# Products without use in the score stage of a criss-cross attention, on TensorE

## What was changed

`keep_warm` issues products of all-ones weights (`ones_b`) with the mask `below`, read four times over: 128 x 128 weights in bf16, 512 columns each, into the whole of a bank. `line_scores(k)` calls it for every line group but the first, four times in the row stage (k from 1 to 5) and once in the column stage (k from 6 to 11), into the bank that the scores of k then overwrite. In the row stage the wait for the operands (`qk_ready`) moves behind these products; in the column stage the wait for `qkc_ready` stays ahead of the first group.

```diff
+                def keep_warm(b, times):
+                    for _ in range(times):
+                        nc.tensor.matmul(b[:], ones_b[:], below[:].rearrange("p (o c) -> p o c", o=1).broadcast_to([P, 4, P]),
+                                         start=True, stop=True)
+
-                def line_scores(k):
+                def line_scores(k, ready=None):
...
                     if k >= 4:
                         pe.wait_ge(maxed, i * NJ + k - 3)
+                    if k >= 1:
+                        keep_warm(bank[k % 4], 4 if k < NCH else 1)
+                    if ready is not None:
+                        pe.wait_ge(qk_ready, i * NCH + ready)
                     for l in range(PAIRS):
...
-                        pe.wait_ge(qk_ready, i * NCH + n)
-                        line_scores(n - 1)
-                pe.wait_ge(qk_ready, i * NCH + NCH)
-                line_scores(NCH - 1)
+                        line_scores(n - 1, n)
+                line_scores(NCH - 1, NCH)
                 pe.wait_ge(qkc_ready, i * NCH + NCH)
                 for k in range(NCH, NJ):
                     line_scores(k)
```

## The computation

```python
def _L0_conv_ref(x, Wq, bq, Wk, bk, Wv, bv, gamma):
    q = jnp.einsum('bchw,oc->bohw', x, Wq) + bq[None, :, None, None]
    k = jnp.einsum('bchw,oc->bohw', x, Wk) + bk[None, :, None, None]
    v = jnp.einsum('bchw,oc->bohw', x, Wv) + bv[None, :, None, None]
    h = x.shape[2]
    energy_H = jnp.einsum('bchw,bcjw->bhwj', q, k)
    energy_W = jnp.einsum('bchw,bchj->bhwj', q, k)
    att = jax.nn.softmax(jnp.concatenate([energy_H, energy_W], axis=-1), axis=-1)
    ...
x = x + _L0_conv_ref(_ln_c(x), ...)
t = _to_tokens(x)
t = t + _L0_ffn_ref(_ln_t(t), ...)
```

## Where the time went without the edit

| what | value |
|---|---|
| median of three runs | 1590.64 us (1589.55 to 1592.96) |
| profiled execution: time, span | 1594.26 us, 1592.5 us |
| mean granted TensorE clock | 0.874 |
| TensorE products busy | 1250.9 us, 79% |
| VectorE busy | 876.6 us, 55% |
| ScalarE busy | 649.9 us, 41% |
| GpSimd busy | 682.9 us, 43% |

### Profiler output for the unedited kernel

The page is one execution under the profiler, slowest core; times in us unless marked ns, Lnnn a source line. Parts: engine busy times, 40 slices in busy tenths (PEclk is TensorE's granted clock), DMA queues, the critical chain, the costliest instruction groups (busy, mean ns, idle before and its releaser), DMA issues. The chain is left out here.

```text
span 1592.5 us, 28072 instructions
## 1 busy us (share of the span) xinstructions
PE 1250.9 (79%) x9604; PEld 1091.9 (69%) x9605; DVE 876.6 (55%) x2584; ACT 649.9 (41%) x1299; POOL 682.9 (43%) x674
## 2 busy tenths in 40 slices
PE   3479789879869969969978978790299788898880
PEld 3377678678659759749758767660299787887880
DVE  4505864864765664873774586554155455555461
ACT  0442544444355165155254254310155454554440
POOL 5010107207306404603601710715377777777773
PEclk9679979969969969978987987985599999999995
DMA  4996103103203112112211300622477899999986
GB/s 169 424 379 277 60 10 131 74 3 128 83 4 113 42 62 88 65 62 71 82 60 41 114 1 14 181 66 74 171 229 226 325 323 340 360 358 369 350 311 239
DMA packets 67264, 257.86 MB, mean 162 GB/s; under 512 B 15296, under 2 KB 19744, under 8 KB 61728
## 3 DMA queue, kind: packets, MB, share of 16 engines
q1 hardware_dynamic: 28464, 114.04, 21.1%
q0 software_dynamic: 31776, 123.45, 20.0%
q10 hardware_dynamic: 6912, 18.88, 3.0%
HBM read 113.51 MB, written 142.66 MB: 161 GB/s over the span
## 5 line engine op out<-in xcount | busy, mean ns | idle before, releaser
L359 POOL DMA_INDIRECT slots_dram<-x2t,slot x288 | 285.1, 990 | 550.1 <-DVE slot L875 464.7
L1131 POOL DMA_INDIRECT y_dram<-ybuf,y_to x320 | 320.4, 1001 | 118.9 <-issue 62.8
L1167 PE MATMUL bank<-three_at,hT 128*128 x640 | 170.0, 389 | 41.4 <-DVE ybuf L1264 41.3
L1264 DVE SCALAR_TENSOR_TENSOR ybuf<-bank,weight,pages_in 128x256 f32<-128x256 f32 x320 | 144.2, 480 | 73.9 <-PE bank L1167 73.9
L594 PE MATMUL bank<-PT,XT 96*128 96x96 f32 x1536 | 183.4, 274 | 0.1
L594 PEld LDWEIGHTS bank<-PT,XT 96*128 96x128 f32 x1536 | 177.8, 192 | 0.8 <-issue 0.3
L1157 PEld LDWEIGHTS bank<-xT,key 128*128 128x128 f32 x1280 | 170.7, 194 | 8.6 <-ACT xT L1196 0.2
L1157 PE MATMUL bank<-xT,key 128*128 128x128 f32 x1280 | 171.4, 278 | 0.0
L1167 PEld LDWEIGHTS bank<-three_at,hT 128*128 128x128 f32 x640 | 109.5, 193 | 58.0 <-issue 48.1
L701 ACT COPY XT<-bank 96x512 f32<-96x512 f32 x192 | 104.3, 589 | 91.0 <-PE bank L582 90.8
L433 PE MATMUL bank<-Z,wvT 128*128 128x384 f32 x384 | 134.7, 500 | 8.4 <-DVE X L785 6.9
(11 more groups left out here) (176 smaller groups left out, 2108.3 us busy)
## 6 DMA issues: line engine op xcount, KB each, us to landing
slots_dram<-x2t POOLq DMA_DIRECT2D x18, 2340.0 KB, 29.8
pages_in<-slots_dram SPq DMA_DIRECT2D x80, 520.0 KB, 5.5
y_in<-y_dram SPq DMA_DIRECT2D x48, 768.0 KB, 7.2
out_dram<-o_out ACTq DMA_DIRECT2D x48, 384.0 KB, 7.7
three_at<-in_x SPq DMA_DIRECT2D x4, 2304.0 KB, 9.0
X<-in_x SPq DMA_DIRECT2D x4, 2304.0 KB, 8.4
R<-rsum_row SPq DMA_DIRECT2D x8, 1152.0 KB, 6.8
y_dram<-ybuf,y_to POOLq DMA_INDIRECT x320, 5.1
```

The lines of the kernel that those rows point to most:

```text
L359: nc.gpsimd.indirect_dma_start(out=slots_d, out_offset=bass.IndirectOffsetOnAxis(ap=slot[:, t, k:k + 1], axis=0), in_=x2t[:, t, :], in_off ...
L1131: nc.gpsimd.indirect_dma_start(out=y_d, out_offset=bass.IndirectOffsetOnAxis(ap=y_to[:, u % UN:u % UN + 1], axis=0), in_=ybuf[:, u % UN, : ...
L1167: nc.tensor.matmul(bank[4 + (2 * k + h) % 4][:, 0:C], hT[:, k % XP, h, :], vals_sb[:, bass.ds(es[h], 1), :], start=True, stop=True).then_i ...
L1264: stt(ybuf[:, u % UN, :], bank[4 + u % 4][:, 0:C], weight[:, r, u % PG:u % PG + 1], pages_in[:, r, u % PG, 0:C], ALU.mult, ALU.add).then_i ...
```

## A guess before measuring

TensorE at the low clock was taken to bound the column stage: 2.6 us more, less 0.64 us, 2.0 us an image, 16 us over eight, or 8 us if the clock rises; between them 1600 us, range 1584 to 1609.

## Measured

Change in run time: +0.76%.

The kernel with the change took 1603.91 us, median of four runs (1601.32 to 1610.14), against 1591.8 us for the kernel before on the same chip (1589.55 to 1594.72): ratio 1.0076, 95% interval 1.0054 to 1.0098. It is slower, by 0.8%. The profiled execution took 1602.97 us, with a span of 1601.1 us against 1592.5 us.

A forecast was written before the change was run, and what follows sets the result against it.

The forecast's parts named there:

- The gap: Before the column stage: four products, about 0.85 us, barely fill TensorE's wait for the column operands, so the clock falls.
- The step that failed: Column stage: dense work might raise the clock before the stage ends, leaving about 1 us an image, 8 us.
- a clock that stays low: Column stage: six groups at 1.11 us cost 2.6 us more, less 0.64 us: 2.0 us an image, 16 us over eight.
- one that rises again: Column stage: the clock rises before the stage ends, leaving a loss of about 1 us an image, 8 us.
- The cost of a column product: Column stage: each added product of 512 columns costs 0.43 us at the low clock, a group 1.11 us.
- 0.64 us an image: Row stage: 20 products in waits keep the projection at 1.49 us and remove VectorE's wait of 0.64 us.
- The way to the other side: Column stage: the clock holds, VectorE paces, 1.6 us an image come back, 1578 us; faster overall given 0.25.
- about 0.6 us a group: Column stage: VectorE's pace for the groups if the clock holds, about 0.6 us each.
- the 0.21 us: TensorE: estimated cost of one added product of 512 columns at the high clock, 0.21 us.

## Review

### Why the prediction was right, and which step of it missed

The change made the kernel slower, as forecast: 1603.91 us against a forecast of 1600 us, in the range of 1584 to 1609 us. The main cause is the six products in front of the column scores, which stand on the path of every image while TensorE's clock is at 0.50 (1.2 GHz). With them the column stage takes 6.40 to 6.48 us an image, against 4.24 to 4.33 us before at the same clock. With these six alone, without the 20 products of the row stage, the kernel took 1607.54 us; with the 20 row products alone it took 1590.05 us, against 1591.34 us for the kernel before in the same comparison.

- **The gap stays open, and the clock falls in it.** The forecast said that four products behind the fifth scores would not fill the stretch in which TensorE waits for the column operands. The trace shows the clock at 1.00 until the sixth scores in images 2 to 8, and at 0.50 in the column stage of all eight. With that stretch filled by 14 further products, and the six of the column stage left out, the clock held through the column stage, which then took 3.05 us, and the kernel 1574.2 us. With the six left out and the stretch not filled, the column stage stayed at 0.50 to 0.52 and the kernel took 1590.05 us. So the idle stretch is what sets the low clock there, and this was shown, not only argued.
- **The step that failed: the clock was given a chance to return before the stage ends.** The forecast had about 16 us for a clock that stays low and 8 us for one that rises again, and took a value nearer the second. The clock returned in none of the eight images, though TensorE was busy for up to 5.90 of the stage's 6.48 us. The Trainium skill, page "TensorE: Matmul & The Clock Gate", in its part 1, "The HAM clock gate", states that "the default state is throttled, and activity releases the throttle". The trace agrees where further products fill the idle stretch and the clock holds (0.96 to 1.00 in the column stage); in the column stage of the change the work released nothing while it lasted, and here the measurement decides. The trace of the kernel before already spoke against an early return: behind the turning of the maxima TensorE was busy for 10.16 of 10.20 us, and the clock stayed at 0.50 (stretch, length, busy time of products, weight loads, VectorE, ScalarE and GpSimd, granted clock, DMA share, GB/s):

```profile
714.80:719.00 4.20, 4.16 (x26) 4.16 (x27) 1.94 (x6) 2.47 (x6) 0.00 (x0) 0.50 0.00 0
719.00:722.50 3.50, 3.50 (x24) 3.50 (x23) 0.00 (x0) 2.73 (x6) 0.00 (x0) 0.50 0.02 5
722.50:725.00 2.50, 2.50 (x14) 2.18 (x14) 0.00 (x0) 1.69 (x4) 0.00 (x0) 0.50 0.00 0
```

- **The cost of a column product was put too high.** It was taken as 0.43 us, which made 2.6 us an image. Measured were 2.16 us for six groups, 0.36 us each; a group now starts every 1.01 us instead of every 0.68 us. Weight loads are busy for 4.96 of 6.48 us there, against 3.57 of 4.32 us before; that a load of the scores' weights is hidden behind the product would fit, but was not tested.
- **The row stage gave back less than 0.64 us an image.** The mechanism held: in the image that the forecast was read from, the last projection fell from 2.67 to 1.49 us and VectorE's wait went. But in three of the last seven images the row part had been at 24.83 or 24.84 us before, and nothing was to be won: in two the clock had not fallen by the last projection, in one it had (that projection took 1.98 us) without making the row part longer. Four gave 0.46 to 0.94 us, 2.5 us together, 0.36 us an image over the seven. A change sized on one image of a loop is not the mean of the loop: where the clock falls shifts from image to image.
- **The way to the other side was real, but not for this change.** The forecast said that if the clock held, the stage would run at VectorE's pace and the kernel take 1578 us. With the idle stretch filled by 14 further products and the six column products kept it took 1580.47 us: the six products then cost 0.50 us an image, not 2.16 us.

Over images 2 to 8 the column parts grow by 15.1 us and the row parts shrink by 2.5 us. The 12.6 us that this makes come near the 12.1 us between the medians, but the two profiled executions themselves differ by only 8.6 us in span. The other stretches do not stay put: in the first image a DMA wait behind the stage shrinks by 3.7 us and takes up the loss there, and the stretch from the second scores to the attention of the images went from 163.0 to 160.3 us over images 2 to 8. Why it did was not followed up.

That the forecast of 1600 us came so near is in part luck. Its sum for a clock that stays low was 2.0 us an image, and 1.8 us an image were measured over images 2 to 8, with both terms, 2.6 and 0.64 us, put too high. It then went down to 9.4 us in all for a return of the clock that did not come, while the measured total was held down by the first image and by the stretches just named, which the forecast did not have.

### What to carry to other kernels

Work that only keeps TensorE busy belongs ahead of the wait whose idle time lets the clock fall, and in an amount that fills this wait; behind the wait it stands on the path and is paid at the low clock. Here 20 products in waits cost nothing that could be measured, six behind the wait cost 2.16 us an image, and 14 more ahead of it in the last idle stretch, with the six left out, took the kernel from 1591.34 to 1574.2 us. Read the granted clock of the very stage one wants to speed up, in every round of the loop, before counting on it.

### What the runs showed of the hardware

- In the column stage TensorE was busy for 5.82 to 5.90 of 6.40 to 6.48 us, with six 128 x 128 products of 512 columns in it, and the clock stayed at 0.50 to its end, in 16 of 16 images of the two traces that have these products without the filling. The 48 second scores, 7.92 us without a pause behind a DMA wait, stayed at 0.50 as well, in all images of every trace, also where the clock had held through the column stage.
- Consecutive maxima on VectorE overlap: one is shown with 0.55 us, six back to back take 2.88 us, 0.48 us each on average. The forecast had counted on about 0.6 us a group.
- Ten and eight products of 512 columns at clock 1.00 take 2.33 and 1.90 us, so one more costs 0.215 us, near the 0.21 us that the forecast had by estimate. The Trainium skill, "TensorE: Matmul & The Clock Gate", section "Back-to-back issue gap", gives columns / 2.4 + 2.5 ns for the isolated gap between two products at the full clock, which would be 216 ns by estimate; the trace agrees.
